# Expert rows added by accumulating scatters to a table that holds the residual

**Profile.** The page is one execution under the profiler, slowest core; times in us unless marked ns, Lnnn a source line. Parts: engine busy times, 40 slices in busy tenths (PEclk is TensorE's granted clock), DMA queues, the critical chain, the costliest instruction groups (busy, mean ns, idle before and its releaser), DMA issues.

```text
span 734.0 us, 22951 instructions
## 1 busy us (share of the span) xinstructions
PE 584.4 (80%) x7453; PEld 485.0 (66%) x7454; DVE 484.5 (66%) x1563; ACT 377.5 (51%) x833; POOL 412.1 (56%) x399
## 2 busy tenths in 40 slices
PE   2988868989898897989830089999999999999500
PEld 1655636666566575656520089999999999999500
DVE  3244324788887878688763067777777777777365
ACT  2343435657574655556421056666666666666300
POOL 4566620124776748385866626666666666666500
PEclk9999978999999989899975579999999999999855
DMA  5233311111121212121134166655566665654199
GB/s 159 58 116 105 112 44 41 36 39 53 61 83 62 66 62 68 53 68 61 43 123 123 55 199 174 171 172 171 171 171 171 171 171 171 171 171 119 41 363 320
DMA packets 78250, 87.81 MB, mean 120 GB/s; under 512 B 10977, under 2 KB 62306, under 8 KB 77890
## 3 DMA queue, kind: packets, MB, share of 16 engines
q1 hardware_dynamic: 61090, 64.67, 30.0%
q0 software_dynamic: 8640, 17.97, 7.3%
q10 hardware_dynamic: 8448, 4.20, 1.9%
HBM read 56.25 MB, written 24.31 MB: 110 GB/s over the span
## 4 chain that ended last, share of the span: by engine, by line
PE 63%; DVE 12%; issue 6%; DMA 5%; POOL 5%; DVEq 4%; POOLq 3%; ACT 1%; SPq 1%; ACTq 0%
PE psum L972 21%; PE psum L982 13%; PE psum L853 6%; PE psum L875 4%; POOL sorted_rows L405 4%; DMA arena<-expert_out 4%; DVE neg_max L561 4%; PE psum L860 3%; PE psum L907 2%; PE psum L916 2%; PE psum L958 2%; DVEq L570 1%; POOLq L370 1%; PE psum L890 1%; PE psum L832 1%
## 5 line engine op out<-in xcount | busy, mean ns | idle before, releaser
L417 POOL DMA_INDIRECT expert_out<-y_out,y_index x142 | 178.3, 1256 | 97.1 <-ACT y_out L781 74.0
L405 POOL DMA_INDIRECT sorted_rows<-rows,index x128 | 125.1, 978 | 48.3 <-issue 39.4
L972 PE MATMUL psum<-xt_high,w_high 128*128 128x256 f32 (+1 forms) x426 | 126.4, 297 | 0.0
L972 PE MATMUL psum<-xt_high,w_rest 128*128 128x256 f32 (+1 forms) x426 | 120.7, 283 | 0.0
L972 PE MATMUL psum<-xt_rest,w_high 128*128 128x256 f32 (+1 forms) x426 | 119.9, 281 | 0.0
L982 PE MATMUL psum<-w_sb,hidden_t 128*128 x852 | 106.3, 275 | 0.0
L720 ACT COPY arena<-psum 128x512 f32<-128x512 f32 x128 | 69.6, 586 | 65.1 <-PE psum L853 64.8
L982 PEld LDWEIGHTS psum<-w_sb,hidden_t 128*128 128x128 f32 x852 | 100.9, 191 | 0.0
L561 DVE TENSOR_REDUCE neg_max<-psum 128x16 fp32r<-128x1024 f32 x64 | 75.3, 1218 | 28.5 <-PE psum L875 28.5
L392 POOL TENSOR_TENSOR v_blk<-v_all,const_sb 128x256 f32<-128x256 f32 x64 | 38.3, 619 | 95.7 <-PE psum L916 87.6
L658 DVE TENSOR_TENSOR w_rest<-w_in,w_high 128x704 fp32r<-128x704 f32 x71 | 63.4, 892 | 42.3 <-ACT w_high L765 41.6
(11 more groups left out here) (150 smaller groups left out, 940.8 us busy)
## 6 DMA issues: line engine op xcount, KB each, us to landing
w_in<-in_w SPq DMA_DIRECT2D x71, 352.0 KB, 3.2
row_in<-sorted_rows SPq DMA_DIRECT2D x71, 132.0 KB, 3.2
arena<-expert_out SPq DMA_DIRECT2D x16, 512.0 KB, 6.7
x_all<-in_x SPq DMA_DIRECT2D x16, 256.0 KB, 3.2
arena<-in_ctx SPq DMA_DIRECT2D x16, 256.0 KB, 2.8
q_ring<-q_all SPq DMA_DIRECT2D x32, 128.0 KB
k_mask<-k_all SPq DMA_DIRECT2D x128, 32.0 KB
out<-x_all ACTq DMA_DIRECT2D x16, 256.0 KB, 6.5
```

What stands on the lines that cost most here:

```text
L405: pool.indirect_dma_start(sorted_rows, bass.IndirectOffsetOnAxis(ap=index[s][:, k, q:q + 1], axis=0), rows[s][:, q, :], None).then_inc(sca ...
L417: pool.indirect_dma_start(expert_out, bass.IndirectOffsetOnAxis(ap=y_index[s][:, h:h + 1], axis=0), y_out[s][:, h, :], None).then_inc(y_se ...
L972: last = pe.matmul(bank[1 + n][0:width, k * UNIT:k * UNIT + UNIT], w_part[s][:, at:at + width], x_part[s][:, :], start=k == 0 and m == 0, ...
```

**Starting point.**

| | before |
|---|---|
| median of 3 runs | 735.2 us (730.64 to 739.57) |
| the profiled execution | 735.8 us, span 734.0 us |
| PE busy | 584.4 us (80%) |
| DVE busy | 484.5 us (66%) |
| ACT busy | 377.5 us (51%) |
| POOL busy | 412.1 us (56%) |
| L417, scatters of expert rows | x142, 178.3 us on POOL |
| loads of `expert_out` | x16, 512 KB each, 6.7 us from issue to landing |
| stores of `out` | x16, 256 KB each, 6.5 us from issue to landing |

**Reference program.**

```python
x = x + tanh(g_xattn) * attention(layernorm(x), ctx)
# mixture: xf = layernorm(x), one row per token
logits = xf @ gate_w.T
tw, ti = top_k(logits, 2)
cw = zeros((T, E)).at[arange(T)[:, None], ti].add(softmax(tw))
out = 0
for e in range(E):                      # E = 8, hidden width H = 352
    h = silu(xf @ w1[e].T) * (xf @ w3[e].T)
    out = out + cw[:, e:e + 1] * (h @ w2[e].T)
x = x + tanh(g_ffn) * out
```

**Change tried.**

`expert_out` (two rows per token) becomes `summed`, with one row per token. Each group of eight token blocks of the residual is stored to it from `x_all` during attention, by SyncE. The scatter of a unit gets `compute_op=add`, so both experts of a token add to the same row. As two such additions to one row must not overlap, GpSimd reads from the table at which unit the expert of this unit begins, and waits until all units before that one have landed; SyncE counts landed units in `all_sent`, seven steps behind its loads. Units of one expert don't wait for each other. The `combine` sweep is gone: at the end two DMAs copy `summed` to `out`, DRAM to DRAM. The table gets one more entry per unit.

```diff
+AT_STORE = 9
+SENT_LAG = 7
...
-        expert_out = nc.dram_tensor("expert_out", (TRASH + 2 * E * UNIT, D), FP32, kind="Internal").ap()
+        summed = nc.dram_tensor("summed", (TOKENS + 2 * E * UNIT, D), FP32, kind="Internal").ap()
...
         @block.sync, operand_step (attention)
+                g = group_of(i, j, AT_STORE)
+                if g is not None:
+                    sp.wait_ge(x2_read, RG // 2 * (g + 1))
+                    sp.dma_start(sum_v[:, bass.ds(g * RG, RG), :],
+                                 x_all[:, bass.ds(g * RG * D, RG * D)].rearrange("p (q d) -> p q d", q=RG)).then_inc(x2_stored, 16)
...
         @block.sync (experts and end)
+            def count_sent(i, j):
+                if past(i * UNROLL3 + j, SENT_LAG) and experts.live(i, j, SENT_LAG):
+                    sp.wait_ge(y_sent[(j - SENT_LAG) % 4], (i * (UNROLL3 // 4) + (j - SENT_LAG) // 4 + 1) * 2 * 16)
+                    sp.sem_inc(all_sent, 1)
...
-            experts(sp, 0, unit_step)
-            for s in range(4):
-                sp.wait_ge(y_sent[s], (UNITS + 3 - s) // 4 * 2 * 16)
-
-            def y_step(i, j):
-                s, n = j % 4, i * UNROLL4 + j
-
-                if combine.reached(i, j, 4):
-                    sp.wait_ge(sum_ready, n - 3)
-                sp.dma_start(y_in[s].rearrange("p (n k d) -> p n k d", n=PG, k=TOPK),
-                             y_v[:, bass.ds(n * PG, PG), :, :]).then_inc(y_loaded[s], 16)
-
-            combine(sp, 0, y_step)
-            sp.wait_ge(stored, GROUPS * 16)
+            sp.sem_inc(all_sent, 1)
+            experts(sp, SENT_LAG, unit_step)
+            for half in range(2):
+                at = slice(half * B // 2, (half + 1) * B // 2)
+                sp.dma_start(out_flat[at, :], sum_flat[at, :]).then_inc(stored, 16)
+            sp.wait_ge(stored, 2 * 16)
...
         @block.gpsimd, send_step
+                first = pool.value_load(unit_first[0:1, bass.ds(t, 1)], min_val=1, max_val=UNITS)
+                pool.wait_ge(all_sent, first)
+                carry_wait()
                 for h in range(2):
-                    pool.indirect_dma_start(expert_out, bass.IndirectOffsetOnAxis(ap=y_index[s][:, h:h + 1], axis=0),
-                                            y_out[s][:, h, :], None).then_inc(y_sent[s], 16)
+                    pool.indirect_dma_start(summed, bass.IndirectOffsetOnAxis(ap=y_index[s][:, h:h + 1], axis=0),
+                                            y_out[s][:, h, :], None, compute_op=ALU.add).then_inc(y_sent[s], 16)
...
         @block.vector (table and experts)
+            dve.tensor_tensor(skipped, passed, tiles_of[:, :].unsqueeze(1).to_broadcast([P, UNITS, E]), ALU.mult)
+            dve.drain()
+            dve.tensor_reduce(unit_f[:, 2, :], skipped, AX.X, ALU.add)
+            dve.drain()
+            dve.tensor_scalar(unit_first[:, :], unit_f[0:1, 2, :], 1.0, None, ALU.add)
...
-                    dve.tensor_tensor(y_index[s4][:, :], meta[s4][:, :, 0], is_second[:, :], ALU.add)
+                    dve.tensor_copy(y_index[s4][:, :], meta[s4][:, :, 0])
...
-            def sum_step(i, j):
...
-            combine(dve, 0, sum_step)
...
-            def store_step(i, j):
...
-            combine(act, 0, store_step)
```

More of the change, by code:

```diff
@@ L37 @@
 EPS = 1e-5
-UNROLL1, UNROLL2, UNROLL3, UNROLL4 = 4, 8, 8, 4
+UNROLL1, UNROLL2, UNROLL3 = 4, 8, 8
 AT_CHOOSE, AT_PLACE, AT_SPREAD, AT_FILL, AT_SEND = 6, 7, 8, 9, 10
+AT_STORE = 9
+SENT_LAG = 7
 E, H, TOPK = 8, 352, 2
@@ L49 @@
 ROW = D + 4
-TRASH = TOPK * TOKENS
 UNITS = (TOPK * TOKENS + E * (UNIT - 1)) // UNIT
@@ L170, in build @@
         skipped = table_room[:, UNITS * E:2 * UNITS * E].rearrange("p (t e) -> p t e", e=E)
-        unit_f = arena[:, 4096:4096 + 2 * UNITS].rearrange("p (k t) -> p k t", k=2)
+        unit_f = arena[:, 4096:4096 + 3 * UNITS].rearrange("p (k t) -> p k t", k=3)
         unit_rank = sb("unit_rank", [P, UNITS])
@@ L174, in build @@
         unit_expert = sb("unit_expert", [1, UNITS], I32)
+        unit_first = sb("unit_first", [1, UNITS], I32)
         unit_weight = sb("unit_weight", [1, UNITS], I32)
         y_index = [sb(f"y_index{s}", [P, 2], U32) for s in range(4)]
-        y_in = [arena[:, 1024 * s:1024 * s + PG * TOPK * D] for s in range(4)]
         sorted_rows = nc.dram_tensor("sorted_rows", (NULL_ROW + E * UNIT, ROW), FP32, kind="Internal").ap()
-        expert_out = nc.dram_tensor("expert_out", (TRASH + 2 * E * UNIT, D), FP32, kind="Internal").ap()
+        summed = nc.dram_tensor("summed", (TOKENS + 2 * E * UNIT, D), FP32, kind="Internal").ap()
         psum = es.enter_context(nc.psum_tensor("psum", [P, 4096], FP32))
@@ L214, in build @@
         y_sent = [sem(f"y_sent{s}") for s in range(4)]
-        y_loaded, sum_ready = [sem(f"y_loaded{s}") for s in range(4)], sem("sum_ready")
+        x2_stored, all_sent = sem("x2_stored"), sem("all_sent")
         stored, wait_carried = sem("stored"), sem("wait_carried")
@@ L219, in build @@
         x_v = x.rearrange("(n c) s d -> (c s) n d", c=2)
-        out_v = out.rearrange("(n c) s d -> (c s) n d", c=2)
-        y_v = expert_out[0:TRASH, :].rearrange("(n p k) d -> p n k d", p=P, k=TOPK)
+        sum_v = summed[0:TOKENS, :].rearrange("(n p) d -> p n d", p=P)
+        sum_flat = summed[0:TOKENS, :].rearrange("(b s) d -> b (s d)", b=B)
+        out_flat = out.rearrange("b s d -> b (s d)")
         class Sweep:
@@ L250, in build @@
         project, attend = Sweep(GROUPS, UNROLL1, 1), Sweep(STEPS, UNROLL2, 2)
-        experts, combine = Sweep(UNITS, UNROLL3, 1), Sweep(GROUPS, UNROLL4, 1)
+        experts = Sweep(UNITS, UNROLL3, 1)
         past = lambda m, first: not isinstance(m, int) or m >= first
@@ L294, in operand_step @@
                 m, s = i * UNROLL2 + j, j % 2
+                g = group_of(i, j, AT_STORE)
[3 more added lines that the diff above has]
+                                 x_all[:, bass.ds(g * RG * D, RG * D)].rearrange("p (q d) -> p q d", q=RG)).then_inc(x2_stored, 16)
+                if not attend.live(i, j):
+                    return
                 if past(m, 2):
@@ L299, in operand_step @@
                     sp.dma_start(k_mask[s][h:P:QUAD, h, :], k_all[h:P:QUAD, bass.ds(m * 2 * P, 2 * P)]).then_inc(op_loaded[s], 16)
-            attend(sp, 0, operand_step)
+            attend(sp, AT_STORE, operand_step)
             sp.wait_ge(scores_done, STEPS)
@@ L313, in _ @@
             sp.wait_ge(table_ready, 1)
+            def count_sent(i, j):
+                if past(i * UNROLL3 + j, SENT_LAG) and experts.live(i, j, SENT_LAG):
+                    sp.wait_ge(y_sent[(j - SENT_LAG) % 4], (i * (UNROLL3 // 4) + (j - SENT_LAG) // 4 + 1) * 2 * 16)
+                    sp.sem_inc(all_sent, 1)
             def unit_step(i, j):
+                count_sent(i, j)
+                if not experts.live(i, j):
+                    return
                 t, s = i * UNROLL3 + j, j % 4
@@ L415, in send_step @@
                 carry_wait()
+                first = pool.value_load(unit_first[0:1, bass.ds(t, 1)], min_val=1, max_val=UNITS)
+                pool.wait_ge(all_sent, first)
+                carry_wait()
                 for h in range(2):
-                    pool.indirect_dma_start(expert_out, bass.IndirectOffsetOnAxis(ap=y_index[s][:, h:h + 1], axis=0),
-                                            y_out[s][:, h, :], None).then_inc(y_sent[s], 16)
+                    pool.indirect_dma_start(summed, bass.IndirectOffsetOnAxis(ap=y_index[s][:, h:h + 1], axis=0),
+                                            y_out[s][:, h, :], None, compute_op=ALU.add).then_inc(y_sent[s], 16)
+            pool.wait_ge(table_ready, 1)
+            pool.wait_ge(x2_stored, RGROUPS * 16)
             experts(pool, 4, send_step)
@@ L542, in fill_rows @@
                 if past(g, 2):
-                    dve.tensor_scalar(rows[s][:, :, D], rows[s][:, :, D], float(2 * RG * P * TOPK), None, ALU.add)
+                    dve.tensor_scalar(rows[s][:, :, D], rows[s][:, :, D], float(2 * RG * P), None, ALU.add)
                 dve.wait_ge(ratio_ready, g + 1)
@@ L998, in constants @@
                np.tile(REGION * np.arange(E), (P, 1)),
-               TOPK * (P * np.arange(2 * RG)[None] + p[:, None]),
+               P * np.arange(2 * RG)[None] + p[:, None],
                np.tile(np.arange(UNITS), (P, 1))]
@@ L1019 @@
     pads = np.zeros((2 * E * UNIT, ROW), np.float32)
-    pads[:, D] = TRASH + np.arange(2 * E * UNIT)
+    pads[:, D] = TOKENS + np.arange(2 * E * UNIT)
     arrays = {
```

**Forecast.** The prediction took the tail as bound by full DMA engines and GpSimd as having slack in the sweep, busy 2.58 of about 3.7 us per unit. It summed 735 - 22 + 3 = 716 us, range 707 to 740 us.

**Outcome.** The edit cost 2.4% of the run time.

| | before | after | ratio (95% interval) |
|---|---|---|---|
| first comparison | 735.1 us | 754.4 us | 1.024 (1.014 to 1.035) |
| second comparison, another chip | 739.8 us | 753.7 us | 1.018 (1.011 to 1.026) |

The kernel became slower by about 2%. The profile used here is the one taken in the second comparison, as the first profiled run was the slowest of its comparison (762.6 us against a fastest of 750.1 us); the span of the later one is 756.9 us against 734.0 us of before.

A forecast was written before the change was run, and what follows sets the result against it.

The forecast's parts named there:

- the tail gives back 22 us: After the last send: 38.8 us of loading, adding and storing become a copy put at 17 us, giving 22 us back.
- GpSimd's register load and second wait hide: GpSimd's send, once per unit: a load of some 0.45 us should hide in the first send's 0.66 us wait for w_rest.
- the stores in attention and the longer table: Storing the residual during attention, and one more table entry per unit: charged with 1 us at most.
- The step that failed: GpSimd's sends in the sweep: 0.96 us, a unit's first 1.62 us; the sum charged nothing for a longer adding send.
- the sentence on the other side: Load, wait or adding send exceeds GpSimd's slack; 71 units pay 0.4 to 0.8 us, about 750 us; slower by over 1%: 0.20.
- Four buffers absorb that: Waits for landing at each change of expert: absorbed by four buffers except the last change, charged with 2 us.
- The 2.2 us for a landing: At each change of expert a send waits 2.2 us for the landing before it, more if adding is slower.
- A slower landing of adding transfers: At changes of expert: the wait may exceed 2.2 us if adding is slower; buffers absorb it except at the last change.

**Why the prediction was wrong.**

The main cause: an adding scatter keeps GpSimd 1.55 us instead of 0.96 us, which takes its whole slack (two sends every 3.71 us against TensorE's 3.69 us for a unit), so that the waits between experts and every small delay lengthen the expert sweep, by 35.6 us against the 23.0 us that the tail gave back. Four kernels show it: the changed one, the one with the addition taken out of the scatters, the one that keeps the addition but sends a token's two rows to rows of their own, with no wait between experts, and the one with both edits. Device times by medians (the changed kernel from another chip, where the kernel before took 739.8 us; the other three beside 739.6 us), and in brackets the sweep from first to last send in the profiled run (258.9 us before):

| | waits between experts | no such waits |
|---|---|---|
| adding scatter | 753.7 us (294.5) | 731.1 us (275.8) |
| plain scatter | 720.4 us (262.3) | 711.9 us (259.7) |

By medians the addition alone costs 19.2 us and the waits alone 8.5 us, 27.7 us in sum, but together they cost 41.8 us; in the sweeps it is 16.1, 2.6 and 34.8 us. The 14 to 16 us between are the interaction: with slack, GpSimd makes a wait good within two units, and without it the wait stays. Taking out the addition alone saved 33 us, taking out the waits alone 23 us. Without either, the ratio to the kernel before is 0.963.

I had forecast 716 us with a range of 707 to 740 us, that is, a faster kernel. Point by point:

- I forecast that the tail gives back 22 us, from the missing last sweep (38.8 us) and a copy of 17 us, both counted from the landing of the last send. That was right: the copy ended 15.3 us after that landing. From the last send's end to the end of the kernel it was 40.0 us before and 17.0 us after, 23.0 us less.
- I forecast that GpSimd's register load and second wait hide, since the first send of a unit, 1.62 us long, was held up by VectorE's forming of w_rest. That was right. With plain scatters and no waits between experts, but all of the new loads, the first send of a unit began 1.53 us after its `y_out` was written instead of 0.81 us, 0.72 us later, but took 0.96 us instead of 1.62 us, 0.66 us less, and the sweep was as long as before (259.7 against 258.9 us). In the kernel before, w_rest began at 538.17 and the send at 538.28, which took 1.62 us; in this one w_rest began at 537.20 and the send at 538.06, when w_rest was almost done, and the send took 0.96 us. The Trainium skill, "SBUF — State Buffer", section "Who interferes with whom", says that a VectorE instruction with two inputs in SBUF contends with a GpSimd instruction that reads SBUF, and that the order of issue decides which of two contenders is held up; the trace agrees for the send that came 0.1 us late, with 1.62 us. An effect the other way round doesn't show: where, with only the addition taken out, a send began at 538.93, just ahead of w_rest at 538.96, w_rest kept its 0.89 us.
- I put the stores in attention and the longer table at 1 us at most. Nothing of them can be seen: five kernels that keep both began their sends of expert rows between 434.0 and 437.8 us, the kernel before at 435.1 us.
- The step that failed: a send was left at its old length, and of the addition I priced only the landing. The term is 0.59 us a send, 1.18 us a unit, where a unit had 1.17 us to spare (3.69 less two sends of 1.26 us, from start to start). With the addition alone taken out, the sweep was 32.2 us shorter where the waits stayed and 16.1 us shorter where they were gone too. The Trainium skill, "DMA: Bandwidth & Descriptors", section "SWDGE vs HWDGE vs iDMA", says that an accumulating DMA has to be issued from GpSimd and that the descriptors of such DMAs are computed by a program there. The packets in the trace agree with more of that work, 144 instead of 32 for a send; that the packets are what takes the 0.59 us is not shown.
- The longer send stood only in the sentence on the other side, with about 750 us, which is close to the 753.7 us measured. That is in part luck. There every unit was to pay 0.4 to 0.8 us, which by its own sum gives 744 to 773 us. In fact the sends alone pay next to nothing (142 at 1.856 us are 263.6 us, 4.7 us more than the old sweep); 19.7 us are the waits and 11 us the small delays.
- From the failed step followed the second miss. "Four buffers absorb that", 2 us for all waits between experts, holds only for an engine that can catch up. With plain scatters the eight waits (seven changes of expert and the step to the padding units) cost 8.5 us by medians and 2.6 us of the sweep in the profiled runs; with adding ones the eight cost 19.7 us of the sweep, and by medians 22.6 us. The 2.2 us for a landing was also read from the very last send. In the sweep GpSimd stood 2.1 to 3.8 us at each of the eight waits with plain scatters, and 2.4 to 3.6 us with adding ones.
- A slower landing of adding transfers isn't what makes the difference. By median they landed 3.3 us after their issue in the kernel with rows apart, and plain ones after 2.2 and 3.0 us in two kernels with a small extra task on GpSimd. But at the changes of expert, where a landing counts, GpSimd's eight waits add up to 26.0 us with plain scatters, five of whose landings took 3.8 to 4.0 us, and to 22.1 us with adding ones. The waits were no shorter, and yet they cost the sweep only 2.6 us. The two kernels with an extra task were meant to replace the addition by other work, but their rounds were 3.03 us a send and 5.25 us a unit, much more than the 1.86 and 3.71 us of the addition. They show only that plain scatters stretch the sweep too once GpSimd's round is long: 71 times 5.25 us is 373 us, and 373.0 us were measured.

**What to carry to other kernels.**

An engine beside the bottleneck is judged by its round against the bottleneck's, not by its busy share: GpSimd was at 56%, but two sends filled 2.5 of a unit's 3.69 us even at their shortest. Where a change gives a helper engine a dearer instruction and a new wait together, their costs do not add, since buffers absorb waits only as long as the engine can run faster than the rest. Before results are summed by adding DMAs, measure how long one of them holds GpSimd, and count the order that the additions need.

**What the hardware showed that I had not expected.**

- An indirect scatter of 128 rows of 512 bytes held GpSimd for 0.96 us as a plain write and for 1.55 us with an addition; it made 32 against 144 packets. The byte count in the profile is the same, and the queue's share of the DMA engines rose from 7.3 to 16.2%.
- Plain scatters don't always land in the 2.2 us of the last one: at the changes of expert in the kernel with plain scatters three landed after 2.2 us and five after 3.8 to 4.0 us. What makes the difference was not tried.
- A short instruction on GpSimd between sends is dear: a clearing of 8 columns (0.12 us) with a drain behind it was followed by 2.9 us of idle time ahead of the next send. A register load and a semaphore wait in the same place left the gap between two adding sends at 0.30 us; where the send follows its data, they start it 0.72 us later. Which of the two, clearing or drain, makes the gap was not tried.
- A copy of 4.2 MB from DRAM to DRAM as two DMAs, issued 0.65 us apart, landed 9.2 and 14.2 us after their issue, about 280 GB/s of data (4.2 MB in 14.9 us from the first issue to the last landing).
